# Path products summed by TensorE in five batches, and last-layer statistics made in the first two tile slots, in a four-layer graph network

## The chip, the cores and the metric

The kernel runs on one core of a Trainium2 chip, as one program. The metric is the device time of one execution in microseconds (us). Engines: PE (TensorE, matmul; PEld its weight loads), DVE (VectorE), ACT (ScalarE), POOL (GpSimd, which issues the indirect DMAs here), SP (which issues most other DMAs). Each engine has its own instruction stream, run by a sequencer of its own; semaphores order the streams.

## The reference, cut to what matters

There are N = 10000 nodes with 512 features, 5000 edges (`src`, `dst`, `edge_attr_512`), and four layers, each on `h = relu(layernorm(x))` or the like, with residuals. The change touches the third layer and the second half of the fourth:

```
# layer 2 (the third): 64 "paths" between 16 segments of 32 features
x1 = h[src].reshape(-1, 16, 32);  x2 = edge_attr.reshape(-1, 16, 32)
contrib  = path_coeffs[None, :, None] * x1[:, i1, :] * x2[:, i2, :]      # i1, i2, i3: path_indices columns
edge_out = zeros(E, 16, 32).at[:, i3, :].add(contrib)
x = x + zeros(N, 512).at[dst].add(edge_out.reshape(-1, 512))
# layer 3 (the fourth): messages along the edges (left out), and for every node
h = maximum(layernorm(x), 0)
x = x + prelu(messages + h @ folded weights)
```

The path indices are inputs: the kernel reads them at run time.

## The kernel before

**Path products** (`path_products`, from line 1696). Edges, sorted by destination, are padded to 40 tiles of 128 (a tile's edges lie on the 128 partitions); a group is four tiles (`GT`). The stage works in two halves of 20 tiles (`BT`). POOL gathers node rows into `h` (L1737) and edge attributes into `attr` (L1743), tile by tile, in the order rows of half 0, attributes of half 0, rows of half 1; the attributes of half 1 come when DVE is done with half 0, as there is one `attr` buffer. DVE clears the sums `o`, and makes for each group the layer norm's statistics and coefficients (`norm_statistics`, L761 and L765; `norm_coefficients`, L794 to L798), between which ACT takes a square root (`norm_root`, L779); ACT applies norm and relu in place (L1829). Then DVE runs a loop of 16 turns over the 64 paths, four paths a turn. The three indices of two paths are packed in one word, which DVE's sequencer loads into a register, checks against its bounds and divides (L1802 to L1805). For each path one instruction multiplies 20 tiles x 32 features of `h` by the coefficient and by as much of `attr` (L1807), and a second adds this `term` to the output segment of `o` (L1818):

```
v.wait_ge(accumulated, done + j + 1)
nc.vector.scalar_tensor_tensor(term[:, j], hv[:, :, DS(first, 1), :]..., coef[...], av[:, :, DS(second, 1), :]..., ALU.mult, ALU.mult)
...
v.wait_ge(multiplied, done + j + 1)
v.wait_ge(accumulated, done + j + TERMS)      # with a credit of 4: the add before this one
nc.vector.tensor_tensor(there, there, term[:, j], ALU.add)
```

Adds follow one another through `accumulated`, since two paths may share an output segment. After a half, PE sums the edges of equal destination within each tile (one 128x512 f32 matmul with the 0/1 matrix `same`, L1851), ACT copies the sums to `h` (L1839), and POOL adds them to the node table with indirect DMAs that accumulate (L1757); destinations that cross tiles are completed at the end (`keep_ends`, L864, L869, L874). A scatter must wait for every gather.

**Last layer** (`last_layer`). 20 groups of four tiles of 128 nodes (the last has three). Per group ACT normalizes (`last_h`, L2206), PE transposes (L2248), ACT and DVE split the result in a high and a low part (L2213, L2158), PE multiplies three products of the parts with the split weights (`product3`, L154 to L156: 12 matmuls a tile), DVE, ACT, DVE and POOL finish (L2177, L2234, L2188, L2136). `node_groups_two_ahead` calls each engine's `body(group, nxt, after)`: while PE multiplies `group`, tile by tile (a *slot*, k = 0 to 3), ACT, PE and DVE prepare the same tile of `nxt`, and DVE and ACT make the statistics and coefficients of `after`, the group two ahead: one tile's statistics in each slot (`measure`, L2153), and in slot k = 3 the aggregates (`norm_pool`, L773), ACT's root and the coefficients. SP loads four groups deep, each load after the store of the group whose buffer it takes.

Of the kernel before, what the change touches and what calls it, by code (L numbers as in the profile page):

```python
# [1690 lines left out]
BT = ET // 2  # L1691
TERMS = 4
BG = BT // GT


def path_products(nc, t, rows, edge_attr, paths, coeffs):


    with ExitStack() as ctx:
# [7 lines left out]

        h, attr, o = sb("h", [P, ET, D]), sb("attr", [P, BT, D]), sb("o", [P, BT, D])
        term = sb("term", [P, TERMS, BT, EXT])
        same = sb("same", [P, 2, GT, P])  # L1710
        coef, ids, code = sb("coef", [P, PATHS]), sb("ids", [1, PATHS, 3], I32), sb("code", [1, PATHS // 2], I32)
        code_f = sb("code_f", [1, 2, PATHS])
        psum = [ctx.enter_context(nc.psum_tensor(f"path_ps{i}", [P, D], F32)) for i in range(8)]
        norm = make_norm(nc, ctx, "pathn")
        cut = make_cut_sum(nc, ctx, 0, t.ends[0], "path_cut", psum[0])
        consts, coded_step = sem("consts"), sem("coded_step")
        ALL = 2 * BG
        gathered, attr_got, scattered = [sem(f"gathered{b}") for b in range(ALL)], sem("attr_got"), sem("scattered")
        relued, cleared, multiplied, accumulated = sem("relued"), sem("cleared"), sem("multiplied"), sem("accumulated")
        widened, summed, copied = sem("widened"), sem("summed"), sem("copied")  # L1720

        with nc.Block() as block:
            @block.sync
            def _(sp):
                sp.dma_start(coef[:], coeffs.rearrange("(o d) -> o d", o=1).to_broadcast([P, PATHS])).then_inc(consts, 16)
                sp.dma_start(ids[:].rearrange("o a b -> o (a b)"), paths.rearrange("(o a) b -> o (a b)", o=1)).then_inc(consts, 16)
                for g in range(ALL):
                    sp.wait_ge(copied, GT * (g + 1))
                    keep_ends(sp, cut, g, h[P - 1:P, g * GT:(g + 1) * GT, :])
                load_kept_ends(sp, cut)  # L1730

            @block.gpsimd
            def _(pl):
                def gather_rows(batch):
                    for k in range(BT):
                        col = batch * BT + k
# [3 lines left out]
                def gather_attr(batch):  # L1740
                    for k in range(BT):
                        col = batch * BT + k
                        nc.gpsimd.indirect_dma_start(out=attr[:, k, :], out_offset=None, in_=edge_attr,  # L1743
                                                     in_offset=bass.IndirectOffsetOnAxis(ap=t.eid[0][:, col:col + 1], axis=0)).then_inc(attr_got, 16)

                gather_rows(0)
                gather_attr(0)
                gather_rows(1)
                pl.wait_ge(accumulated, PATHS + TERMS)
                gather_attr(1)  # L1750
                for g in range(ALL):
                    pl.wait_ge(gathered[g], GT * 16)
                for batch in range(2):
                    for k in range(BT):
                        col = batch * BT + k
                        pl.wait_ge(copied, col + 1)
                        nc.gpsimd.indirect_dma_start(out=rows, out_offset=bass.IndirectOffsetOnAxis(ap=t.node[0][:, col:col + 1], axis=0),  # L1757
                                                     in_=h[:, col, :], in_offset=None, compute_op=ALU.add).then_inc(scattered, 16)
                pl.wait_ge(scattered, 16 * ET)
# [3 lines left out]
            def _(v):  # L1763
                norm_credit_vector(v, norm)
                v.sem_inc(accumulated, TERMS)
                v.wait_ge(consts, 32)

                nc.vector.tensor_scalar(code_f[:, 0], ids[:, :, 2], float(SEG), None, ALU.mult).then_inc(coded_step, 1)
                v.wait_ge(coded_step, 1)
                nc.vector.tensor_tensor(code_f[:, 1], code_f[:, 0], ids[:, :, 1], ALU.add).then_inc(coded_step, 1)  # L1770
                v.wait_ge(coded_step, 2)
                nc.vector.tensor_scalar(code_f[:, 0], code_f[:, 1], float(SEG), None, ALU.mult).then_inc(coded_step, 1)
                v.wait_ge(coded_step, 3)
                nc.vector.tensor_tensor(code_f[:, 1], code_f[:, 0], ids[:, :, 0], ALU.add).then_inc(coded_step, 1)
                v.wait_ge(coded_step, 4)
                pairs = code_f[:, 1].rearrange("o (a two) -> o a two", two=2)
                nc.vector.tensor_scalar(code_f[:, 0, 0:PATHS // 2], pairs[:, :, 1], float(SEG ** 3), None, ALU.mult).then_inc(coded_step, 1)
                v.wait_ge(coded_step, 5)
                nc.vector.tensor_tensor(code[:], code_f[:, 0, 0:PATHS // 2], pairs[:, :, 0], ALU.add).then_inc(coded_step, 1)
                v.wait_ge(coded_step, 6)  # L1780
                for batch in range(2):
                    if batch:
                        v.wait_ge(summed, BT)
                    hv, av, ov = (x.rearrange("p t (s k) -> p t s k", k=EXT) for x in (h[:, batch * BT:(batch + 1) * BT, :], attr[:], o[:]))
                    nc.vector.memset(o[:], 0.0).then_inc(cleared, 1)
                    for b in range(BG):
                        g = batch * BG + b
# [4 lines left out]
                    v.wait_ge(attr_got, BT * 16 * (batch + 1))  # L1792
                    v.wait_ge(cleared, batch + 1)
                    with v.Fori(0, PATHS // TERMS) as i:
                        path = TERMS * i
                        done = PATHS * batch + path
                        third = []

                        def multiply(j):

                            if j % 2 == 0:
                                word.append(v.value_load(code[0:1, DS(i * (TERMS // 2) + j // 2, 1)], min_val=0, max_val=SEG ** 6 - 1))  # L1802
                            own = word[-1] % SEG ** 3 if j % 2 == 0 else word[-1] // SEG ** 3
                            first, second = own % SEG, (own // SEG) % SEG
                            third.append(own // SEG ** 2)  # L1805
                            v.wait_ge(accumulated, done + j + 1)
                            nc.vector.scalar_tensor_tensor(term[:, j], hv[:, :, DS(first, 1), :].rearrange("p t o k -> p t (o k)"), coef[:, DS(path + j, 1)],  # L1807
                                                           av[:, :, DS(second, 1), :].rearrange("p t o k -> p t (o k)"), ALU.mult, ALU.mult).then_inc(multiplied, 1)

                        word = []  # L1810
                        multiply(0)
                        for j in range(TERMS):
                            if j + 1 < TERMS:
                                multiply(j + 1)
                            v.wait_ge(multiplied, done + j + 1)
                            v.wait_ge(accumulated, done + j + TERMS)
                            there = ov[:, :, DS(third[j], 1), :].rearrange("p t o k -> p t (o k)")
                            nc.vector.tensor_tensor(there, there, term[:, j], ALU.add).then_inc(accumulated, 1)  # L1818

            @block.scalar  # L1820
            def _(a):
                norm_credit_scalar(a, norm)
                for batch in range(2):
                    for b in range(BG):
                        g = batch * BG + b
# [5 lines left out]
                    a.wait_ge(accumulated, PATHS * (batch + 1) + TERMS)  # L1831
                    for b in range(BG):
                        g = batch * BG + b
# [3 lines left out]
                        for k in range(GT):  # L1837
                            a.wait_ge(summed, GT * g + k + 1)
                            nc.scalar.copy(h[:, g * GT + k, :], psum[4 * (g % 2) + k][:]).then_inc(copied, 1)  # L1839
# [3 lines left out]
            def _(pe):  # L1843
                for g in range(ALL):
                    if g % BG == 0:
                        pe.wait_ge(accumulated, PATHS * (g // BG + 1) + TERMS)
                    pe.wait_ge(widened, g + 1)
                    for k in range(GT):
                        if g >= 2:
                            pe.wait_ge(copied, GT * (g - 2) + k + 1)  # L1850
                        nc.tensor.matmul(psum[4 * (g % 2) + k][:], same[:, g % 2, k, :], o[:, (g % BG) * GT + k, :], start=True, stop=True).then_inc(summed, 1)  # L1851
# [476 lines left out]
```

## Time and profile before

| | |
|---|---|
| three runs | 3428.12 us median, 3424.88 to 3429.99 |
| the profiled execution | 3419.55 us, with a span of 3417.8 us |
| busy, share of the span | PE 70%, DVE 60%, ACT 35%, POOL 32% |
[...]
| path stage, first gather to last scatter's issue | 2318 to 2722 us |
| last layer | 3110 to 3418 us |

The span runs from the first to the last instruction of one execution. A timeline row gives start, duration, engine, line, operation, output and inputs, count, and in brackets the engine's idle time before it with what ended it ("issue": nothing that the profile shows). Rows of several instructions (x4) cover them with the gaps between. [...]

### The profile page before, as it was taken

What the parts mean: (1) busy time and instruction counts of PE and PEld (TensorE: products, weight loads), DVE (VectorE), ACT (ScalarE), POOL (GpSimd) and SP (SyncE); (2) the same over time, 40 slices, a digit from 0 to 9 for tenths busy, and PEclk for the clock granted to TensorE, in tenths of its full rate; (3) what the DMA queues carried; (4) which work ended last, traced back from release to release, by engine and by line L of the source; (5) the groups of instructions that cost most, each with busy time, mean ns of one, the idle gap of its engine ahead of it and who ended that gap; (6) DMA issues with size and microseconds to landing.
All of it is one profiled execution on the core that took longest, in us unless ns stands there. A gap on an engine that the chain in (4) does not pass through costs nothing. (4 is left out here: it accounts for less than half of the span.)

```text
span 3417.8 us, 37171 instructions
## 1 busy us (share of the span) xinstructions
PE 2390.3 (70%) x10715; PEld 1873.4 (55%) x10715; DVE 2061.2 (60%) x4489; ACT 1210.3 (35%) x1992; POOL 1082.2 (32%) x1099
## 2 busy tenths in 40 slices
PE   4475799997799995334599859990020249996998
PEld 3422688886688884332377627780000048874776
DVE  7524556565444444885588517775858357653776
ACT  2006344443333331665455421111030123443554
POOL 0133211110770001304232243226050357783333
PEclk9987899998899997656899979995565669998999
DMA  1127554552866663886677488886060456786664
GB/s 62 66 52 260 174 185 171 184 173 104 287 237 230 230 218 88 319 306 222 232 238 231 140 306 295 297 278 189 15 123 0 64 181 205 194 172 170 221 222 143
DMA packets 272492, 639.10 MB, mean 187 GB/s; under 512 B 52936, under 2 KB 56087, under 8 KB 259154
## 3 DMA queue, kind: packets, MB, share of 16 engines
q1 hardware_dynamic: 162096, 325.30, 27.2%
q0 software_dynamic: 69472, 189.41, 21.6%
q10 hardware_dynamic: 40800, 122.89, 9.3%
q8 instruction: 60, 0.98, 0.1%
q14 instruction: 64, 0.52, 0.0%
HBM read 383.81 MB, written 253.69 MB: 187 GB/s over the span
## 5 line engine op out<-in xcount | busy, mean ns | idle before, releaser
L1851 PE MATMUL path_ps<-path_o,path_same 128*128 128x512 f32 x80 | 41.6, 669 | 354.9 <-ACT path_same L1836 194.0
L154 PE MATMUL down_ps<-down_zh,down_wl 128*128 128x512 f32 (+1 forms) x640 | 250.1, 391 | 41.4 <-DVE down_zl L1363 41.4
L154 PE MATMUL gcn_rps<-gcn_wh,gcn_al 128*128 128x512 f32 x632 | 251.3, 398 | 10.2 <-DVE gcn_al L1593 10.1
L154 PE MATMUL up_yps<-up_ah,up_wl 128*128 128x512 f32 (+1 forms) x640 | 251.1, 392 | 1.4 <-DVE up_al L1104 1.4
L156 PE MATMUL down_ps<-down_zh,down_wh 128*128 128x512 f32 (+1 forms) x640 | 249.9, 390 | 0.0
L155 PE MATMUL down_ps<-down_zl,down_wh 128*128 128x512 f32 (+1 forms) x640 | 249.9, 390 | 0.0
L156 PE MATMUL up_yps<-up_ah,up_wh 128*128 128x512 f32 (+1 forms) x640 | 248.4, 388 | 0.0
L156 PE MATMUL gcn_rps<-gcn_wh,gcn_ah 128*128 128x512 f32 x632 | 247.0, 391 | 0.0
L155 PE MATMUL gcn_rps<-gcn_wl,gcn_ah 128*128 128x512 f32 x632 | 247.0, 391 | 0.0
L155 PE MATMUL up_yps<-up_al,up_wh 128*128 128x512 f32 (+1 forms) x640 | 246.2, 385 | 0.0
L1851 PEld LDWEIGHTS path_ps<-path_o,path_same 128*128 128x128 f32 x80 | 16.2, 214 | 379.9 <-DVE path_o L1818 346.6
L1356 DVE CAST down_zh<-down_z 128x512 fp32r<-128x512 f32 (+1 forms) x160 | 71.3, 446 | 241.9 <-PE down_ps L156 221.0
L1109 DVE BATCH_NORM_STATS2 stats<-up_y 128x512 f32 (+2 forms) x160 | 105.3, 677 | 152.0 <-ACT up_y L1153 152.0
L1641 ACT CAST gcn_ah<-gcn_tps 128x512 fp32r<-128x512 f32 x158 | 84.2, 596 | 285.5 <-PE gcn_tps L1674 285.1
L1562 POOL DMA_INDIRECT gcn_agg<-seg_a,gcn_index x158 | 151.0, 955 | 67.8 <-issue 35.9
L2136 POOL TENSOR_TENSOR last_out<-last_x,last_side 128x512 f32<-128x512 f32 x79 | 101.5, 1285 | 207.9 <-DVE last_side L2188 207.9
L1469 PE MATMUL out_ps<-ident,out_u 128*128 128x128 f32 x316 | 71.8, 421 | 132.1 <-ACT out_u L1440 132.1
L1153 ACT ACTIVATE up_y<-up_yps,up_bias 128x512 f32<-128x512 f32 (+1 forms) x160 | 104.0, 673 | 158.5 <-PE up_yps L156 149.4
L154 PEld LDWEIGHTS down_ps<-down_zh,down_wl 128*128 128x128 f32 x640 | 120.4, 188 | 69.7 <-issue 41.6
L1333 ACT ACTIVATE down_y<-down_ps,down_bias 128x512 f32<-128x512 f32 (+1 forms) x80 | 53.3, 679 | 259.7 <-PE down_ps L156 259.2
L1807 DVE SCALAR_TENSOR_TENSOR path_term<-path_h,path_coef,path_attr 128x640 f32 x128 | 110.2, 881 | 55.5 <-DVE path_o L1818 30.2
L1469 PEld LDWEIGHTS out_ps<-ident,out_u 128*128 128x128 f32 x316 | 64.3, 226 | 139.4 <-issue 80.9
(366 smaller groups left out, 6725.3 us busy)
## 6 DMA issues: line engine op xcount, KB each, us to landing
y<-up_y ACTq DMA_DIRECT2D x38, 1024.0 KB, 3.9
down_z<-y SPq DMA_DIRECT2D x19, 2048.0 KB
sides<-down_const SPq DMA_DIRECT2D x20, 1024.0 KB
seg_a<-gcnseg_out SPq DMA_DIRECT2D x20, 1024.0 KB, 5.9
up_x<-in_x SPq DMA_DIRECT2D x19, 1024.0 KB, 5.2
y<-down_y ACTq DMA_DIRECT2D x19, 1024.0 KB, 4.5
out_x<-in_x SPq DMA_DIRECT2D x19, 1024.0 KB, 7.9
out_u<-y SPq DMA_DIRECT2D x19, 1024.0 KB, 10.3
```

The lines of the kernel that those rows point to most:

```text
L154: nc.tensor.matmul(out, wl, ah, start=first, stop=False)
L155: nc.tensor.matmul(out, wh, al, start=False, stop=False)
L156: return nc.tensor.matmul(out, wh, ah, start=False, stop=last)
L1109: nc.vector.bn_stats(stats[:, m, DS(g, 1), :].rearrange("p o s -> p (o s)"), y[:, m, 0:(TAIL if tail else GR)]).then_inc(measured, 1)
L1153: nc.scalar.activation(y[:, m, 0:cols], y_ps[m % 4][:, 0:cols], ACT.Identity, bias=bias[:, 0, m:m + 1]).then_inc(biased, 1)
L1356: nc.vector.tensor_copy(zh[:, m, 0:cols], z[:, par, m, 0:cols]).then_inc(halved, 1)
L1469: mm = nc.tensor.transpose(psum[4 * par + k][:, c, :], u[:, slot, c, k * P:(k + 1) * P], t.ident[:])
L1562: nc.gpsimd.indirect_dma_start(out=agg[:, par, k, :], out_offset=None, in_=t.seg_in, in_offset=bass.IndirectOffsetOnAxis(ap=index[:, par, ...
L1641: nc.scalar.copy(ah[:, par, k], turn_ps[k][:]).then_inc(halved, 1)
L1807: nc.vector.scalar_tensor_tensor(term[:, j], hv[:, :, DS(first, 1), :].rearrange("p t o k -> p t (o k)"), coef[:, DS(path + j, 1)], av[:, ...
L1851: nc.tensor.matmul(psum[4 * (g % 2) + k][:], same[:, g % 2, k, :], o[:, (g % BG) * GT + k, :], start=True, stop=True).then_inc(summed, 1)
L2136: nc.gpsimd.tensor_tensor(out[:, par, k, :], x[:, slot, k, :], side[:, slot, k, :], ALU.add).then_inc(finished, 1)
```

## The change

Two parts. **In `path_products`** the two halves become five batches of eight tiles (`BT = 8`), and the loop over paths is written out. The index words are replaced by two tables of ready offsets, made by two DVE instructions; DVE's sequencer loads four offsets for two paths, PE's four for four paths, both without a bounds check. DVE only multiplies (128 x 256 elements an instruction) into one of eight `term` buffers; PE adds each `term` to its output segment in PSUM by a matmul with the identity. All eight banks hold the sums (16 segments x 8 tiles x 32), opened and closed in each batch by matmuls with a row of zeros; ACT and DVE copy four banks each to `o`, and PE's segment sums follow into the same banks. Coefficients of two batches are made ahead, those of a batch after that between the batches; `attr` has two buffers; scatters and attribute gathers alternate on POOL, a gather from the third batch on waiting for the products two batches before; `apply` on ACT makes, per group, the root, a wait for the coefficients, and norm and relu. **In `last_layer`** DVE makes two tiles' statistics in each of slots 0 and 1, and aggregates, root and coefficients come in slot 2.

```diff
-BT = ET // 2
-TERMS = 4
-BG = BT // GT
+BT = 8
+BATCHES = ET // BT
+TERMS = 8
...
             def _(pl):
...
+                for batch in range(2):
+                    gather_rows(batch)
+                    gather_attr(batch)
+                for batch in range(2, BATCHES):
+                    gather_rows(batch)
+                gather_attr(2)
+                for g in range(EG):
+                    pl.wait_ge(gathered[g], GT * 16)
+                for batch in range(BATCHES):
+                    scatter(batch)
+                    if batch + 3 < BATCHES:
+                        gather_attr(batch + 3)
...
             def _(v):
...
+                nc.vector.tensor_scalar(pair_at[:], ids[:, :, 0:2], float(EXT), None, ALU.mult).then_inc(pairs_listed, 1)
+                nc.vector.tensor_scalar(sum_at[:], ids[:, :, 2], float(BT * EXT), None, ALU.mult).then_inc(sums_listed, 1)
...
+                def products(batch):
+                    first_col = batch * BT
                     v.wait_ge(relued, BT * (batch + 1))
+                    v.wait_ge(attr_got[batch % 2], BT * 16 * (batch // 2 + 1))
+                    for n in range(PATHS):
+                        done = PATHS * batch + n
+                        if n % 2 == 0:
+                            _, at = nc.values_load_multi_w_load_instructions(pair_at[0:1, n:n + 2, :]..., engines=[mybir.EngineType.DVE],
+                                                                             min_val=0, max_val=D - EXT, skip_runtime_bounds_check_because="path indices are below SEG")
+                        one, two = at[2 * (n % 2)], at[2 * (n % 2) + 1]
+                        if done >= TERMS:
+                            v.wait_ge(accumulated, done - TERMS + 1)
+                        nc.vector.scalar_tensor_tensor(term[:, done % TERMS, :]..., h[:, first_col:first_col + BT, DS(one, EXT)],
+                                                       coef[:, n:n + 1], attr[:, batch % 2, :, DS(two, EXT)], ALU.mult, ALU.mult).then_inc(multiplied, 1)
+
+                coefficients(0)
+                coefficients(1)
+                for batch in range(BATCHES):
+                    products(batch)
+                    if batch:
+                        v.wait_ge(summed, BT * batch)
+                    for n in range(4, 8):
+                        v.wait_ge(closed, 8 * batch + n + 1)
+                        nc.vector.tensor_copy(o_bank(n), bank(n)).then_inc(taken_v, 1)
+                    if batch + 2 < BATCHES:
+                        coefficients(batch + 2)
...
             def _(a):
...
+                apply(0)
+                apply(1)
+                for batch in range(BATCHES):
...
+                    for n in range(4):
+                        a.wait_ge(closed, 8 * batch + n + 1)
+                        nc.scalar.copy(o_bank(n), bank(n)).then_inc(taken_a, 1)
+                    for k in range(BT):
+                        col = batch * BT + k
+                        a.wait_ge(summed, col + 1)
+                        nc.scalar.copy(h[:, col, :], bank(k)).then_inc(copied, 1)
+                    if batch + 2 < BATCHES:
+                        apply(batch + 2)
...
             def _(pe):
...
+                for batch in range(BATCHES):
+                    for n in range(8):
+                        if batch:
+                            pe.wait_ge(copied, BT * (batch - 1) + n + 1)
+                        nc.tensor.matmul(bank(n), nothing_row[:, 0:P], nothing_row[:], start=True, stop=False)
+                    for n in range(PATHS):
+                        done = PATHS * batch + n
+                        if n % 4 == 0:
+                            _, at = nc.values_load_multi_w_load_instructions(sum_at[0:1, n:n + 4], engines=[mybir.EngineType.PE], ...)
+                        pe.wait_ge(multiplied, done + 1)
+                        nc.tensor.matmul(total[:, DS(at[n % 4], BT * EXT)], t.ident[:], term[:, done % TERMS, :], start=False, stop=False).then_inc(accumulated, 1)
+                    for n in range(8):
+                        nc.tensor.matmul(bank(n), nothing_row[:, 0:P], nothing_row[:], start=False, stop=True).then_inc(closed, 1)
+                    pe.wait_ge(taken_a, 4 * (batch + 1))
+                    pe.wait_ge(taken_v, 4 * (batch + 1))
+                    for k in range(BT):
+                        g = (batch * BT + k) // GT
+                        pe.wait_ge(widened, g + 1)
+                        nc.tensor.matmul(bank(k), same[:, g % 2, k % GT, :], o[:, :, k, :], start=True, stop=True).then_inc(summed, 1)
...
-                        if after and k < tiles_of(after[5]):
-                            measure(after, k)
-                        if after and k == GT - 1:
+                        for n in range(2 * k, 2 * k + 2):
+                            if after and n < tiles_of(after[5]):
+                                measure(after, n)
+                        if after and k == 2:
                             norm_pool(nc, v, norm, after[0], after[1], tiles_of(after[5]))
                         if nxt and k < tiles_of(nxt[5]):
                             lower(nxt, k)
-                        if after and k == GT - 1:
+                        if after and k == 2:
                             norm_coefficients(nc, v, norm, after[0], after[1], tiles_of(after[5]))
...
-                        if after and k == GT - 1:
+                        if after and k == 2:
                             root(after)
```

## Rows read from the trace of the kernel before

**Rows 1.** Busy time by stretch: start:end, length, PE, PEld, DVE, ACT, POOL, clock, DMA, GB/s.
```profile
2372.00:2495.00 123.00, 0.00 (x0) 0.00 (x0) 102.25 (x128) 0.20 (x1) 20.59 (x17) 0.50 0.14 40
2495.00:2558.00 63.00, 20.40 (x40) 7.98 (x40) 27.67 (x71) 30.26 (x50) 50.24 (x40) 0.69 0.88 162
3110.00:3418.00 308.00, 259.71 (x1264) 210.10 (x1264) 227.25 (x516) 149.00 (x257) 101.54 (x79) 0.96 0.59 200
```

**Rows 2.** Timeline of POOL and DVE at the path stage's start: start us, us, instruction.
```profile
2318.42 0.94 POOL L1737 DMA_INDIRECT path_h<-x,other  x1 [41.32 <-POOLq L1512]
2337.19 2.46 DVE L761 BATCH_NORM_STATS2 pathn_stats<-path_h 128x6 f32<-128x512 f32 x4
2341.65 2.46 DVE L761 BATCH_NORM_STATS2 pathn_stats<-path_h 128x6 f32<-128x512 f32 x4
2367.20 0.95 POOL L1743 DMA_INDIRECT path_attr<-in_edge_attr,eid  x1 [0.30 <-issue]
2372.57 1.68 DVE L1807 SCALAR_TENSOR_TENSOR path_term<-path_h,path_coef,path_attr 128x640 f32 x2 [17.46 <-issue]
```

**Rows 3.** Timeline of DVE over one turn of four paths.
```profile
2480.34 1.68 DVE L1807 SCALAR_TENSOR_TENSOR path_term<-path_h,path_coef,path_attr 128x640 f32 x2 [0.91 <-DVE path_o L1818]
2481.94 0.82 DVE L1818 TENSOR_TENSOR path_o<-path_o,path_term 128x640 f32 x1
2482.93 0.88 DVE L1807 SCALAR_TENSOR_TENSOR path_term<-path_h,path_coef,path_attr 128x640 f32 x1 [0.17 <-DVE path_o L1818]
...
2486.28 0.83 DVE L1818 TENSOR_TENSOR path_o<-path_o,path_term 128x640 f32 x1 [0.20 <-DVE path_o L1818]
2488.00 1.68 DVE L1807 SCALAR_TENSOR_TENSOR path_term<-path_h,path_coef,path_attr 128x640 f32 x2 [0.89 <-DVE path_o L1818]
```

**Rows 4.** Groups by line: shapes, count | busy us, mean ns | idle before.
```profile
L1807 DVE SCALAR_TENSOR_TENSOR path_term<-path_h,path_coef,path_attr 128x640 f32 x128 | 110.2, 881 | 55.5 <-DVE path_o L1818 30.2 <-issue 23.0
L1839 ACT COPY path_h<-path_ps 128x512 f32<-128x512 f32 x40 | 23.4, 586 | 25.1 <-PE path_ps L1851 25.1
...
L420 DVE SCALAR_TENSOR_TENSOR scratch<-sort_ps,hot_lo 128x128 f32<-128x128 f32 x80 | 22.9, 291 | 12.6 <-PE sort_ps L448 11.2 <-DVE scratch L420 0.6 <-DVE tabs L413 0.5
```

**Rows 5.** Busy time by stretch, around the segment sums (columns as in Rows 1).
```profile
2505.00:2521.00 16.00, 12.15 (x27) 4.50 (x25) 0.00 (x0) 9.40 (x17) 12.28 (x13) 1.00 0.71 208
```

**Rows 6.** Timeline of PE, segment sums of the second half.
```profile
2681.62 6.43 PE L1851 MATMUL path_ps<-path_o,path_same 128*128 128x512 f32 x8 [160.89 <-DVE path_o L1818]
2689.24 3.70 PE L1851 MATMUL path_ps<-path_o,path_same 128*128 128x512 f32 x8 [1.19 <-ACT path_same L1836]
```

**Rows 7.** Timeline of POOL at the path stage's end.
```profile
2684.57 1.55 POOL L1757 DMA_INDIRECT x<-path_h,node  x1 [127.41 <-ACT path_h L1839]
...
2719.96 1.56 POOL L1757 DMA_INDIRECT x<-path_h,node  x1 [0.30 <-issue]
```

**Rows 8.** Timeline of PE, DVE and ACT in the last layer, around one group's end.
```profile
3230.29 0.70 DVE L2177 TENSOR_TENSOR last_rps<-last_side,last_rps 128x512 f32<-128x512 f32 x1 [0.65 <-PE last_rps L156]
3230.89 0.69 DVE L2153 BATCH_NORM_STATS2 lastn_stats<-last_x 128x6 f32<-128x512 f32 x1
3233.68 0.74 DVE L2188 SCALAR_TENSOR_TENSOR last_side<-last_bend,last_rest,last_rps 128x512 f32<-128x512 f32 x1
3233.87 0.81 ACT L2206 ACTIVATE last_h<-last_x,lastn_shift,lastn_scale 128x512 f32<-128x512 f32 x1 [0.94 <-DVE lastn_shift L798]
3234.81 0.65 PE L2248 MATMUL last_tps<-ident,last_h 128*128 128x128 f32 x4 [1.37 <-ACT last_h L2206]
3238.07 0.60 PE L2248 MATMUL last_tps<-ident,last_h 128*128 128x128 f32 x4
3249.22 0.65 PE L2248 MATMUL last_tps<-ident,last_h 128*128 128x128 f32 x4 [1.39 <-ACT last_h L2206]
```

**Rows 9.** Waits of PE in the last layer: us in total, times, longest.
```profile
PE last_tps L2248 <- ACT last_h L2206: 23.9, 18, 1.7
```

**Rows 10.** DMA issues in the last layer: KB each, median us to landing.
```profile
last_x<-x SPq DMA_DIRECT2D x11, 1024.0 KB, 7.8
```

More of the change, by code:

```diff
@@ L1706, in sem, with bank, o_bank @@
             return nc.alloc_semaphore(f"path_{what}")
-        h, attr, o = sb("h", [P, ET, D]), sb("attr", [P, BT, D]), sb("o", [P, BT, D])
-        term = sb("term", [P, TERMS, BT, EXT])
+        h, attr, o = sb("h", [P, ET, D]), sb("attr", [P, 2, BT, D]), sb("o", [P, SEG, BT, EXT])
+        term = sb("term", [P, TERMS, BT * EXT])
         same = sb("same", [P, 2, GT, P])
-        coef, ids, code = sb("coef", [P, PATHS]), sb("ids", [1, PATHS, 3], I32), sb("code", [1, PATHS // 2], I32)
-        code_f = sb("code_f", [1, 2, PATHS])
-        psum = [ctx.enter_context(nc.psum_tensor(f"path_ps{i}", [P, D], F32)) for i in range(8)]
+        coef, ids = sb("coef", [P, PATHS]), sb("ids", [1, PATHS, 3], I32)
+        pair_at, sum_at = sb("pair_at", [1, PATHS, 2], I32), sb("sum_at", [1, PATHS], I32)
+        nothing_row = sb("nothing_row", [1, D], BF16)
+        total = ctx.enter_context(nc.psum_tensor("path_total", [P, SEG * BT * EXT], F32))
         norm = make_norm(nc, ctx, "pathn")
[L1715 to L1720, printed above, removed]
+        cut = make_cut_sum(nc, ctx, 0, t.ends[0], "path_cut", total[:, 0:D])
+        consts, pairs_listed, sums_listed, blank = sem("consts"), sem("pairs_listed"), sem("sums_listed"), sem("blank")
+        gathered, attr_got, scattered = [sem(f"gathered{g}") for g in range(EG)], [sem(f"attr_got{p}") for p in range(2)], sem("scattered")
+        relued, multiplied, accumulated = sem("relued"), sem("multiplied"), sem("accumulated")
+        closed, taken_a, taken_v, widened, summed, copied = (sem(s) for s in ("closed", "taken_a", "taken_v", "widened", "summed", "copied"))
+        def bank(n):
+            return total[:, n * D:(n + 1) * D]
+        def o_bank(n):
+            return o[:, 2 * n:2 * n + 2].rearrange("p s t k -> p (s t k)")
         with nc.Block() as block:
@@ L1734, in gather_rows @@
                 def gather_rows(batch):
-                    for k in range(BT):
-                        col = batch * BT + k
+                    for col in range(batch * BT, (batch + 1) * BT):
                         nc.gpsimd.indirect_dma_start(out=h[:, col, :], out_offset=None, in_=rows,
@@ L1740, in gather_attr, with scatter @@
                 def gather_attr(batch):
+                    if batch >= 2:
+                        pl.wait_ge(multiplied, PATHS * (batch - 1))
                     for k in range(BT):
                         col = batch * BT + k
[L1743 to L1755, printed above, removed]
+                        nc.gpsimd.indirect_dma_start(out=attr[:, batch % 2, k, :], out_offset=None, in_=edge_attr,
+                                                     in_offset=bass.IndirectOffsetOnAxis(ap=t.eid[0][:, col:col + 1], axis=0)).then_inc(attr_got[batch % 2], 16)
+                def scatter(batch):
+                    for col in range(batch * BT, (batch + 1) * BT):
                         pl.wait_ge(copied, col + 1)
@@ L1758, in _ @@
                                                      in_=h[:, col, :], in_offset=None, compute_op=ALU.add).then_inc(scattered, 16)
+                for batch in range(2):
[4 more added lines that the diff above has]
+                gather_attr(2)
+                for g in range(EG):
+                    pl.wait_ge(gathered[g], GT * 16)
[3 more added lines that the diff above has]
+                        gather_attr(batch + 3)
                 pl.wait_ge(scattered, 16 * ET)
@@ L1764, in _, with coefficients @@
                 norm_credit_vector(v, norm)
-                v.sem_inc(accumulated, TERMS)
+                nc.vector.memset(nothing_row[:], 0.0).then_inc(blank, 1)
                 v.wait_ge(consts, 32)
[L1768 to L1787, printed above, removed]
+                nc.vector.tensor_scalar(pair_at[:], ids[:, :, 0:2], float(EXT), None, ALU.mult).then_inc(pairs_listed, 1)
+                nc.vector.tensor_scalar(sum_at[:], ids[:, :, 2], float(BT * EXT), None, ALU.mult).then_inc(sums_listed, 1)
+                v.wait_ge(pairs_listed, 1)
+                def coefficients(batch):
+                    for g in (2 * batch, 2 * batch + 1):
                         v.wait_ge(gathered[g], GT * 16)
@@ L1790, in _ @@
                         norm_coefficients(nc, v, norm, g, g % 2, GT)
+                def products(batch):
+                    first_col = batch * BT
                     v.wait_ge(relued, BT * (batch + 1))
[L1792 to L1818, printed above, removed]
@@ new lines, in products @@
+                    v.wait_ge(attr_got[batch % 2], BT * 16 * (batch // 2 + 1))
+                    for n in range(PATHS):
+                        done = PATHS * batch + n
+                        if n % 2 == 0:
+                            _, at = nc.values_load_multi_w_load_instructions(pair_at[0:1, n:n + 2, :].rearrange("o a b -> o (a b)"), engines=[mybir.EngineType.DVE],
+                                                                             min_val=0, max_val=D - EXT, skip_runtime_bounds_check_because="path indices are below SEG")
+                        one, two = at[2 * (n % 2)], at[2 * (n % 2) + 1]
+                        if done >= TERMS:
+                            v.wait_ge(accumulated, done - TERMS + 1)
+                        nc.vector.scalar_tensor_tensor(term[:, done % TERMS, :].rearrange("p (t k) -> p t k", k=EXT), h[:, first_col:first_col + BT, DS(one, EXT)],
+                                                       coef[:, n:n + 1], attr[:, batch % 2, :, DS(two, EXT)], ALU.mult, ALU.mult).then_inc(multiplied, 1)
@@ L1822, in _, with apply @@
                 norm_credit_scalar(a, norm)
-                for batch in range(2):
-                    for b in range(BG):
-                        g = batch * BG + b
+                def apply(batch):
+                    for g in (2 * batch, 2 * batch + 1):
                         norm_root(nc, a, norm, t, g, g % 2, GT)
@@ L1830, in _ @@
                                                  scale=norm.scale[:, g % 2, k:k + 1]).then_inc(relued, 1)
-                    a.wait_ge(accumulated, PATHS * (batch + 1) + TERMS)
-                    for b in range(BG):
-                        g = batch * BG + b
+                apply(0)
+                apply(1)
+                for batch in range(BATCHES):
+                    for g in (2 * batch, 2 * batch + 1):
                         if g >= 2:
@@ L1836, in _ @@
                         nc.scalar.copy(same[:, g % 2], t.same[0][:, g * GT:(g + 1) * GT, :]).then_inc(widened, 1)
-                        for k in range(GT):
-                            a.wait_ge(summed, GT * g + k + 1)
-                            nc.scalar.copy(h[:, g * GT + k, :], psum[4 * (g % 2) + k][:]).then_inc(copied, 1)
+                    for n in range(4):
[7 more added lines that the diff above has]
+                        apply(batch + 2)
                 take_cut_sum(nc, a, cut)
@@ L1843, in _ @@
             def _(pe):
[L1844 to L1851, printed above, removed]
+                pe.wait_ge(blank, 1)
+                pe.wait_ge(sums_listed, 1)
+                for batch in range(BATCHES):
[6 more added lines that the diff above has]
+                        if n % 4 == 0:
+                            _, at = nc.values_load_multi_w_load_instructions(sum_at[0:1, n:n + 4], engines=[mybir.EngineType.PE], min_val=0, max_val=(SEG - 1) * BT * EXT,
+                                                                             skip_runtime_bounds_check_because="path indices are below SEG")
+                        pe.wait_ge(multiplied, done + 1)
[8 more added lines that the diff above has]
+                        nc.tensor.matmul(bank(k), same[:, g % 2, k % GT, :], o[:, :, k, :], start=True, stop=True).then_inc(summed, 1)
                 pe.wait_ge(copied, ET)
```

1 line of the change is left out of this document (removed).

## The prediction

> **What bounds the kernel now.** I read the busy slices first: no engine is at its limit over the span, so the two stages that the diff touches are read by themselves. The busy time by stretch shows what the path stage is: in the 123 us of a half's products PE does nothing, ACT and POOL next to nothing, and DVE alone is busy; between the two halves stand 63 us without a product [rows 1]. So DVE's order bounds the stage. The timeline says how. A turn of four paths takes 7.66 us (2480.34 to 2488.00), of which the eight 128x640 operations could take 6.2; the rest is idle time after the turn's end and inside it, where DVE's own sequencer fetches an index word and waits for the add before [rows 3]. In the last layer PE is the bound: it is busy 260 of 308 us at a granted clock of 0.96 [rows 1], and the waits give one cause of idle time, 18 waits for ACT's `last_h` [rows 9], one for each group that has a group two ahead.
>
> **Part 1, the start of the products.** Before, 40 gathers at 1.25 us stand ahead of the first product: the last issue ends at 2368.15, the product starts at 2372.57 [rows 2]. Of these 4.4 us I give 1.5 to the first index word (below) and 2.9 to landing. After, 24 gathers do (rows, attributes, rows of 8): 2318.42 + 23 x 1.25 + 0.95 + 2.9 = 2351.0, then one group's statistics, 4.46 us from one group's start to the next [rows 2], and a first index load of 1.0: 2356.5. **-16.1 us.** Clearing `o` and coding the indices go too, beside the gathers: nothing.
>
> **Part 2, one product.** 128 products of 128x640 become 320 of 128x256, and the adds go to PE. DVE: 881 ns at 640 columns and 291 ns at 128 [rows 4] give 0.44 at 256; two in a row start 0.80 apart instead of 0.88 [rows 3], so 0.40 each. PE: four 128x512 f32 matmuls take 3.70 us [rows 6], 0.46 for 256 columns at full clock. Neither is the limit I expect; DVE's index loads are. No row shows a load of four words. The nearest is the load of one: DVE's second add of a turn can't be dispatched before the first product's end (2480.34 + 0.88, plus a hand-over), some 2481.4, and the next product, with an index word to load, check and take apart, starts at 2482.93 [rows 3]: 1.5 us at most. A hand-over with its register work and dispatch takes 0.20 in all (the row at 2486.28) [rows 3], so the six or so other instructions of that path are worth 0.4 to 0.6, and the load about 0.9. Without check and division, with two products per load: 0.9 + 2 x 0.13 = 1.16 per pair, **P = 0.58 us** a product, as DVE's arithmetic (0.80 a pair) runs beside it. Bounds: 0.46 (PE's own) and 0.78 (1.55 a pair, the whole old path). PE's sequencer loads four sums per four products, 0.9 + 4 x 0.3 = 2.1, or 0.53: under DVE's, and eight `term` buffers lie between the two.
>
> [...]
>
> **Part 3, between batches.** After a batch's last product: PE's last matmul 0.5; eight closing matmuls of 512 columns, of which twelve and four transposes fit in 3.26 us [rows 8], so under 0.25 each; four copies of `o` banks each on ACT and DVE, 0.6 each [rows 4], beside the closing: 4.5 in all. Then PE's eight segment sums at 0.9 (7.2) and ACT's last copy: 12.5. Only then does ACT come to the square root of the next batch but one, so DVE, with its statistics long made, waits: root and coefficients 1.5, a whole second group 4.5, an index load 0.9. That makes **19 us** a batch for the first three. The fourth has no coefficients left: DVE runs eight products ahead, PE opens its banks at 13, and I take 10. After the fifth the first scatter can go 6.3 us after the last product (4.5, one sum, one copy). From the first product to the first scatter of the last batch: 320P + 3 x 19 + 10 + 6.3 = 320P + 73.3; with 0.58, 258.9. Before, to the second half's first scatter: 2684.57 - 2372.57 = 312.0 [rows 2, 7]. **-53.1 us.**
>
> **Part 4, the last scatters.** Twenty issues follow each other at 1.86 (2684.57 to 2721.52) [rows 7]; now eight, 14.9. **-22.1 us.** The other 32 and the attribute gathers of batches 2 to 4 (24 x 1.25) are issued during products, at most 25 us of POOL per batch of some 56; POOL waits there for `multiplied` and `copied` in the order in which they come. If that cover were gone, a batch would cost its excess over 56, which no row suggests. The edges' kept ends ride on SP as before.
>
> Path stage: -16.1 - 53.1 - 22.1 = -91.3; as a formula, 320P - 276.9.
>
> **Part 5, the last layer.** Now the fourth tile's slot holds statistics, aggregates and coefficients in a row: the fourth statistics start at 3230.89, ACT gets the shift at 3233.87, PE's transposes start at 3234.81 after 1.37 idle; a slot without this takes 3.26, this one 4.7 (3249.22 - 3238.07 = 3 slots and the stall) [rows 8]. 18 stalls of 1.5 are 27 us. After, coefficients come a slot (3.2) earlier, so ACT has the shift before it wants it. What is late next is DVE: two statistics of 0.6 in each of slots 0 and 1, where it idles 0.65 today; slot 2 takes 0.6 + 2.2 (3231.5 to 3233.68) + 0.65, or 3.4 against PE's 3.2, and slot 3 drops to 1.9 [rows 8]. So it just fits, and I take **-25 us**, between -27 and 0. A group then takes 12.9 us instead of 14.4; `last_x` lands 7.8 us after its issue [rows 10], and its statistics come some 11 us after it: covered.
>
> **Sum.** -91.3 - 25 = -116.3. The profiled execution took 3419.55 us, which gives 3303. It lies 8.6 us under the median of the runs shown, 3428.12; the same difference there gives **3312**.
>
> **The rivals.** (a) The loads are cheap and PE is the bound, P = 0.46: 320 x 0.46 - 276.9 - 25 = -154.7, 3273. [...] Against it: 1.5 us for one word. (b) The last layer gives nothing, because DVE's fuller slots hand each stall to the next slot: -91.3, 3337. For it: 0.05 us of margin; against it: slot 3 has 1.3 to spare. (c) **Slower:** a load is paid per register, in DVE's sequencer, in the path of every pair. Four at 0.9 and 0.26 make 3.86 a pair, P = 1.93: 320 x 1.93 - 276.9 - 25 = +316, 3744. It decides from 0.94 a product, or 1.6 us for four registers; below that the kernel is still faster. [...]
>
> **How the numbers follow.** Forecast, P from 0.50 to 0.78 with the last layer's gain: 0.52, own range 3286 to 3376. (a) 0.22, (b) 0.11, (c) 0.09, (d) 0.04, a mixture near zero 0.02. Faster are the forecast, (a), (b): 0.85, and part of (c) below its point: 0.86. Within 0.2%, about what a measurement of this kernel can tell from no change, 0.03; slower 0.11. The range 3255 to 3385 leaves out (c), (d) and a little of (a).
>
> **What would show it.** Right: products 0.58 apart on DVE with idle time put down to issue, not to `path_total`; PE at full clock within a batch; 19 us between the batches with DVE waiting for ACT's root; first product near 2356; eight scatters at the end; no PE wait for `last_h` and groups of 12.9 us. Wrong: products 0.9 or more apart, PE's clock near half in the products, or stalls in the last layer's slot 2 or 3.

## The result and the profile after

The changed kernel takes 3279.96 us (median of 4 runs) against 3426.5 for the kernel before, 4 runs on the same chip: a ratio of 0.9574, 95% interval 0.9556 to 0.9592, or -146.5 us. The forecast was 3312, -116; rival (a), 3273, came nearer. The profiled execution of after took 3284.88 us (span 3283.2), the slowest of its four runs, while that of before was faster than its median; so the two traces lie 134.7 us apart, and stage sums below go by the traces.

The page: engines over the span (busy us, share, instructions), then two groups of instructions (shapes, count, busy us, mean ns, idle time before).
```profile
PE 2571.4 (78%) x11435; PEld 2017.2 (61%) x11435; DVE 1987.3 (61%) x4567; ACT 1218.0 (37%) x2012; POOL 1087.5 (33%) x1099
...
L1863 PE MATMUL path_total<-path_term,ident 128*128 128x256 f32 x640 | 149.4, 398 | 49.9 <-DVE path_term L1803 49.9
...
L1803 DVE SCALAR_TENSOR_TENSOR path_term<-path_h,path_coef,path_attr 128x256 f32 x320 | 134.9, 480 | 16.6 <-PE path_total L1863 12.6
```
320 products stand where 128 stood [rows 4], each add is two PE records, and DVE's idle time before a product is now put down to PE's `path_total`. The forecast had wanted it put down to issue, that is, to index loads. The granted clock, over the span, is 0.892 on average where it was 0.865.

Busy time by stretch, first two batches, products and the gaps after them (columns as in [rows 1]):
```profile
2310.00:2359.00 49.00, 7.70 (x27) 4.09 (x25) 19.35 (x65) 10.68 (x17) 28.44 (x30) 0.57 0.62 187
2359.00:2388.00 29.00, 28.37 (x119) 24.57 (x120) 27.15 (x64) 3.25 (x6) 22.43 (x22) 0.90 0.69 199
2388.00:2411.00 23.00, 15.54 (x43) 6.81 (x41) 10.36 (x33) 10.72 (x19) 17.95 (x17) 0.74 0.78 189
2411.00:2440.00 29.00, 28.52 (x121) 24.74 (x122) 26.56 (x64) 3.38 (x6) 6.75 (x5) 0.91 0.36 47
...
2359.00:2364.00 5.00, 4.37 (x10) 3.54 (x11) 4.89 (x12) 3.25 (x6) 4.04 (x4) 0.50 0.60 187
2364.00:2388.00 24.00, 24.00 (x110) 21.02 (x109) 22.26 (x53) 0.00 (x0) 18.38 (x19) 0.98 0.71 201
```
PE, idle through the products before [rows 1], is now busy 28.4 of 29 us of a batch, DVE 27.2. The granted clock is 0.90 there; the last two rows part the first batch: 0.50 in its first 5 us, which follow 32 us without work for PE, and 0.98 from then on.

Timeline of DVE over the first batch and the gap behind it:
```profile
2358.95 5.10 DVE L1803 SCALAR_TENSOR_TENSOR path_term<-path_h,path_coef,path_attr 128x256 f32 x12 [0.70 <-issue]
...
2367.08 20.36 DVE L1803 SCALAR_TENSOR_TENSOR path_term<-path_h,path_coef,path_attr 128x256 f32 x48 [0.40 <-PE path_total L1863]
2391.41 2.48 DVE L1814 COPY path_o<-path_total 128x512 f32<-128x512 f32 x4 [3.97 <-PE path_total L1865]
...
2396.78 0.38 DVE L765 BATCH_NORM_AGGREGATE pathn_mv<-pathn_stats 128x2 f32<-128x6 f32 x4 [0.50 <-DVE pathn_stats L761]
2404.54 0.18 DVE L794 RECIPROCAL pathn_scale<-pathn_root 128x4 f32<-128x4 f32 x1 [7.39 <-ACT pathn_root L779]
...
2547.85 3.25 DVE L1803 SCALAR_TENSOR_TENSOR path_term<-path_h,path_coef,path_attr 128x256 f32 x8
2559.47 0.92 DVE L1803 SCALAR_TENSOR_TENSOR path_term<-path_h,path_coef,path_attr 128x256 f32 x2 [8.37 <-PE path_total L1863]
```
48 products in 20.36 us are 0.42 each; eight that PE doesn't hold back (2547.85) take 3.25, or 0.40. Behind the batch come two waits: 3.97 us until PE has closed the first of the four banks that DVE copies, 7.39 us for ACT's square root.

PE, from its first add on, and ACT in that gap:
```profile
2359.63 30.56 PE L1863 MATMUL path_total<-path_term,ident 128*128 128x256 f32 x128 [31.99 <-DVE path_term L1803]
2390.13 1.90 PE L1865 MATMUL path_total<-path_nothing_row 1*128 1x512 bf16 x8
2394.00 9.69 PE L1871 MATMUL path_total<-path_o,path_same 128*128 128x512 f32 x16 [1.98 <-issue]
2403.62 1.90 PE L1856 MATMUL path_total<-path_nothing_row 1*128 1x512 bf16 x8
```
```profile
2390.55 2.05 ACT L1839 COPY path_o<-path_total 128x512 f32<-128x512 f32 x4 [28.30 <-PE path_total L1865]
2396.08 0.59 ACT L1843 COPY path_h<-path_total 128x512 f32<-128x512 f32 x1 [3.48 <-PE path_total L1871]
...
2403.73 0.59 ACT L1843 COPY path_h<-path_total 128x512 f32<-128x512 f32 x1 [0.27 <-PE path_total L1871]
2404.21 0.30 ACT L779 ACTIVATE pathn_root<-pathn_mv,eps 128x4 f32<-128x4 f32 x1
```
DVE's last product ended at 2387.4; PE closes banks only from 2390.13, because terms still stand before it, and the first bank that DVE takes is the fifth of the eight that PE closes. PE's sums start 6.6 us after that last product. ACT's root could go at 2397.2, when DVE's aggregates are made, but stands behind all eight sum copies until 2404.21.

POOL at the stage's two ends, answering [rows 2] and [rows 7], and PE's waits in the last layer, answering [rows 9]:
```profile
2321.46 0.95 POOL L1744 DMA_INDIRECT path_h<-x,other  x1 [42.08 <-POOLq L1512]
...
2593.31 1.55 POOL L1758 DMA_INDIRECT x<-path_h,node  x1 [28.49 <-ACT path_h L1843]
...
2606.34 1.56 POOL L1758 DMA_INDIRECT x<-path_h,node  x1 [0.30 <-issue]
2612.16 1.45 POOL L874 DMA_INDIRECT x<-path_cut_ends,cut_node  x1 [4.27 <-DMA x<-path_h,node]
```
```profile
PE last_tps L2269 <- ACT last_h L2227: 24.1, 1, 24.1
...
3017.77 3.68 PE L2269 MATMUL last_tps<-ident,last_h 128*128 128x128 f32 x16 [24.06 <-ACT last_h L2227]
```
The rows of the kernel before that answer to the last one of POOL and to the two of PE:
```profile
2725.63 1.44 POOL L874 DMA_INDIRECT x<-path_cut_ends,cut_node  x1 [4.12 <-DMA x<-path_h,node]
...
PE last_tps L2248 <- ACT last_h L2206: 47.9, 19, 24.0
...
3124.76 3.28 PE L2248 MATMUL last_tps<-ident,last_h 128*128 128x128 f32 x16 [24.01 <-ACT last_h L2206]
```
First gather to first product is 37.5 us where 54.2 were; first product to the last batch's first scatter 234.4 where 312.0 were; from there to the scatter of the cut nodes (destinations that cross tiles), which ends the stage, 18.9 where 41.1 were. The path stage is 116.5 us shorter (forecast 91.3). The 18 waits of [rows 9] are gone; the one wait left, at the layer's start, stood there before too (24.0 us), beside those 18. From its first transposes to the end it takes 265.4 us for 293.0, -27.6 (forecast 25). Together -144.1. The traces also show +3.0 us ahead of the path stage and +6.5 in the message stage, whose code is the same; that makes the spans' -134.6. The trace of e6 (below) has the first (+2.7) but hardly the second (+1.5), that of e3 the second (+5.7) but not the first (-2.1); their cause stays open.

### The profile page after: what moved, and what is told of

Its sections match the earlier page's. It is cut to its first block and busy times, and to the rows that moved or that the text cites. A ratio compares the mean times of both kernels' runs of the same rounds, so it can differ in the third digit from the quotient of the medians.

```text
span 3283.2 us, 38598 instructions
## 1 busy us (share of the span) xinstructions
PE 2571.4 (78%) x11435; PEld 2017.2 (61%) x11435; DVE 1987.3 (61%) x4567; ACT 1218.0 (37%) x2012; POOL 1087.5 (33%) x1099
## 3 DMA queue, kind: packets, MB, share of 16 engines
q1 hardware_dynamic: 162096, 325.30, 28.2%
q0 software_dynamic: 69472, 189.41, 22.5%
## 5 line engine op out<-in xcount | busy, mean ns | idle before, releaser
L1863 PE MATMUL path_total<-path_term,ident 128*128 128x256 f32 x640 | 149.4, 398 | 49.9 <-DVE path_term L1803 49.9
L1863 PEld LDWEIGHTS path_total<-path_term,ident 128*128 128x128 f32 x640 | 128.3, 201 | 71.8 <-issue 52.6
L1803 DVE SCALAR_TENSOR_TENSOR path_term<-path_h,path_coef,path_attr 128x256 f32 x320 | 134.9, 480 | 16.6 <-PE path_total L1863 12.6
```

Source lines behind the costliest of these rows:

```text
L1803: nc.vector.scalar_tensor_tensor(term[:, done % TERMS, :].rearrange("p (t k) -> p t k", k=EXT), h[:, first_col:first_col + BT, DS(one, EXT ...
L1863: nc.tensor.matmul(total[:, DS(at[n % 4], BT * EXT)], t.ident[:], term[:, done % TERMS, :], start=False, stop=False).then_inc(accumulated, 1)
```

## The experiments

Each was timed beside the kernel before on its chip; differences "to after" compare ratios.

**The run-time checks back** (e1)
```
- ..., min_val=0, max_val=D - EXT, skip_runtime_bounds_check_because=...)   # DVE; the same for PE
+ ..., min_val=0, max_val=D - EXT)
```


> The changed kernel with the run-time bounds checks back on all index loads (four checks per pair of products on DVE, four per four products on PE). Theory A (the load of four offsets is cheap, some 0.45 us, and the old path of 1.5 us from one dispatch to the next product was mostly check and division): a check costs about 0.3 us, so a pair takes 0.45 + 4 x 0.3 + 0.26 = 1.9 us on DVE's sequencer, 0.95 a product instead of 0.44: 320 x 0.5 = 160 us slower than the changed kernel, about 3440. Theory B (the checks are ordinary register work of about 0.06 us each): 0.95 a pair, 0.48 a product, at most 12 us slower, about 3292.

3428.07 us, ratio 1.0004 (0.9993 to 1.0015): the whole gain is gone. As the last layer's part is still in it, the path stage alone is now longer than before: 437.0 us from first gather to the cut nodes' scatter, for 407.2. Timeline of DVE at the first products, whose term buffers are all free:
```profile
2363.11 0.88 DVE L1803 SCALAR_TENSOR_TENSOR path_term<-path_h,path_coef,path_attr 128x256 f32 x2 [1.85 <-ACT path_h L1827]
2364.92 0.88 DVE L1803 SCALAR_TENSOR_TENSOR path_term<-path_h,path_coef,path_attr 128x256 f32 x2 [0.93 <-issue]
2366.70 0.88 DVE L1803 SCALAR_TENSOR_TENSOR path_term<-path_h,path_coef,path_attr 128x256 f32 x2 [0.91 <-issue]
```
A pair takes 1.80 us instead of 0.80, with nothing to wait for: so four checks add at least 1.0 us, 0.25 each. They have no rows of their own: what the load, the checks and the dispatches cost DVE shows only as the 0.91 to 0.93 us of idle time put down to issue. At 0.90 a product the kernel is level with before; the prediction had put that point at 0.94.

**One load per index** (e2)
```
- at = load(pair_at[0:1, n:n + 2, :])             # every other product, four registers
+ one, two = (load(pair_at[0:1, n, c:c + 1])[0] for c in range(2))
```


> The changed kernel with each of DVE's offsets loaded by a load of its own: four loads of one register per pair of products instead of one load of four. Theory A (a load is paid per instruction, about 0.45 us whatever it fetches): 4 x 0.45 + 0.26 = 2.06 us a pair, 1.03 a product, 320 x 0.59 = 190 us slower than the changed kernel, about 3470. Theory C (a load is paid per register, 0.1 each): 0.7 a pair, still under DVE's arithmetic of 0.80, no change, 3280. My prediction's price of 0.9 a load would give 3.9 a pair, 1.93 a product and 3755.

3413.41 us, ratio 0.9956 (0.9943 to 0.9969). Timeline of DVE:
```profile
2364.40 0.48 DVE L1801 SCALAR_TENSOR_TENSOR path_term<-path_h,path_coef,path_attr 128x256 f32 x1 [0.35 <-issue]
2365.22 0.48 DVE L1801 SCALAR_TENSOR_TENSOR path_term<-path_h,path_coef,path_attr 128x256 f32 x1 [0.34 <-issue]
```
0.82 us a product for two loads and one dispatch, so a load of one register takes at most 0.41. With 0.13 for the dispatch, the prediction's figure, which no run shows by itself, it is an estimate of 0.35; the 0.45 expected was too much. Four by one load and two dispatches fit into 0.80, as e7's first batch shows, 64 products 0.40 apart. So rival (c)'s price per register is wrong, four times 0.35 would not fit; and so is the forecast's 0.9 for one load.

**No index loads** (e3)
```
- one, two = at[2 * (n % 2)], at[2 * (n % 2) + 1]
+ one, two = EXT * (7 * n % SEG), EXT * ((5 * n + 3) % SEG)     # PE's sums: BT * EXT * (11 * n % SEG)
```


> The changed kernel with made-up constant offsets in place of the path indices, so DVE and PE load none (what is left out: reading the indices). Theory A (PE's f32 matmul of 0.43 us is the bound and the loads lie beside the arithmetic): products stay 0.43 to 0.44 apart, time within 5 us of the changed kernel. Theory D (DVE's loads still set the pace): products 0.40 apart on DVE, 10 to 15 us faster.

3276.44 us, ratio 0.9563 (0.9547 to 0.9578), the same as after. Timeline of DVE:
```profile
2360.09 21.63 DVE L1800 SCALAR_TENSOR_TENSOR path_term<-path_h,path_coef,path_attr 128x256 f32<-128x256 f32 x50 [0.23 <-PE path_total L1857]
2385.87 2.48 DVE L1811 COPY path_o<-path_total 128x512 f32<-128x512 f32 x4 [4.15 <-PE path_total L1859]
```
0.43 a product still. The indices are left out here, and nothing is gained: the loads are hidden.

**The last layer's part alone, on the kernel before** (e4): the hunks with `measure(after, n)` and `k == 2`.

> The kernel before with the last-layer part of the change alone. If the 18 stalls go and nothing takes their place: 25 to 28 us faster than before, about 3400, no wait of PE for last_h after the first group, groups 12.8 us apart. If the stalls only move to other slots: within 5 us of before. The rest of the change (about 117 us) then belongs to the path stage.

3395.72 us, ratio 0.9911 (0.9895 to 0.9928), -28.8 by medians. Waits of PE in its last layer:
```profile
PE last_tps L2249 <- ACT last_h L2207: 24.4, 1, 24.4
```
The stalls go with no other edit made, and don't move to other slots: rival (b) is refuted.

**Four term buffers** (e5)
```
- TERMS = 8
+ TERMS = 4
```


> The changed kernel with four term buffers instead of eight. If PE is the bound of the products and ends a batch as many products behind DVE as there are buffers (8 x 0.43 = 3.4 us, the 4 us that DVE waits for the first closed bank), four buffers take 1.7 us off each of the five batch ends: about 8 us faster than the changed kernel, 3272, with DVE's wait before the bank copies down from 4.0 to 2.3 us. If the backlog is not what stands there: no change within 3 us. If four buffers are too few for the hand-over between DVE and PE: products further apart than 0.44 and slower, 0.02 us more a product being 6 us.

3279.78 us, ratio 0.957 (0.9553 to 0.9588), no change. Timeline of DVE over the first batch:
```profile
2358.86 1.67 DVE L1803 SCALAR_TENSOR_TENSOR path_term<-path_h,path_coef,path_attr 128x256 f32 x4 [0.70 <-issue]
2360.86 0.48 DVE L1803 SCALAR_TENSOR_TENSOR path_term<-path_h,path_coef,path_attr 128x256 f32 x1 [0.32 <-PE path_total L1863]
2361.71 0.48 DVE L1803 SCALAR_TENSOR_TENSOR path_term<-path_h,path_coef,path_attr 128x256 f32 x1 [0.37 <-PE path_total L1863]
...
2391.81 2.49 DVE L1814 COPY path_o<-path_total 128x512 f32<-128x512 f32 x4 [2.24 <-PE path_total L1865]
```
```profile
2359.48 31.11 PE L1863 MATMUL path_total<-path_term,ident 128*128 128x256 f32 x128 [32.19 <-DVE path_term L1803]
```
The wait for the bank falls from 3.97 to 2.24, as intended, but DVE now waits at the start, a product every 0.85 us, while PE is granted 0.50 (2359 to 2364 us; 0.97 from then to 2388). The eight buffers had covered that stretch. PE takes 31.1 us for its 128 records where it took 30.6: the backlog at the end was work that PE had to do anyway, and the 8 us expected do not come.

**The roots between the sum copies** (e6)
```
+ if batch + 2 < BATCHES and k in (0, 4):       # ACT's loop over the eight sum copies
+     g = 2 * batch + 4 + k // 4
+     norm_root(nc, a, norm, t, g, g % 2, GT)   # and no longer in apply(batch + 2)
```


> The changed kernel with ACT taking the square roots of the batch two ahead between its copies of the segment sums (before the first and before the fifth) instead of behind all eight. If the gap between batches is set by DVE's wait for that root (7 us in each of the first three gaps), DVE ends its coefficients before PE has opened its banks again, and PE's chain (sums, ACT copies, opening) becomes the gap's end: 6 us less in three gaps, 18 us faster than the changed kernel, 3262. If the sums and copies set the gap anyway: under 5 us.

3258.4 us, ratio 0.9516 (0.9498 to 0.9534): some 20 us less than after, with e8 the fastest kernel here. Timeline of DVE:
```profile
2390.51 2.48 DVE L1814 COPY path_o<-path_total 128x512 f32<-128x512 f32 x4 [3.97 <-PE path_total L1869]
2396.61 0.18 DVE L794 RECIPROCAL pathn_scale<-pathn_root 128x4 f32<-128x4 f32 x1 [0.36 <-ACT pathn_root L779]
...
2402.72 3.65 DVE L1803 SCALAR_TENSOR_TENSOR path_term<-path_h,path_coef,path_attr 128x256 f32 x9 [0.48 <-issue]
```
The wait for the root is 0.36 instead of 7.39; products start again 16.2 us after the last, not 23.4. Three such gaps (16.2, 14.8 and 16.2 us for 23.4, 22.5 and 23.4) are the gain.

**Adds of one record** (e7): `term` and a copy of `ident` as fp32r, the format of the high and low parts in the last layer (`last_ah`, `last_al`), so that an add is one PE record where it was two (320 for 640).

> [...] If PE is the bound: products 0.40 to 0.41 apart instead of 0.435 (DVE's arithmetic), 320 x 0.03 = 10 us, and the backlog of 3.4 us at each of five batch ends goes, 17 us more: about 25 us faster than the changed kernel, 3255. If DVE's arithmetic or loads set the pace: no backlog to remove, within 5 us.

3272.07 us, ratio 0.9541 (0.9515 to 0.9566), some 11 us less than after by ratios and 8 by medians, with intervals that overlap (after's is 0.9556 to 0.9592); 25 were expected. Timeline of DVE, then PE's closing matmuls behind the first batch and the busy time of the first two:
```profile
2361.95 25.42 DVE L1804 SCALAR_TENSOR_TENSOR path_term<-path_h,path_coef,path_attr 128x256 fp32r x64 [0.70 <-issue]
2390.36 2.48 DVE L1815 COPY path_o<-path_total 128x512 f32<-128x512 f32 x4 [2.99 <-PE path_total L1866]
```
```profile
2388.02 3.59 PE L1866 MATMUL path_total<-path_nothing_row 1*128 1x512 bf16 x8
...
2362.00:2387.00 25.00, 24.43 (x62) 17.72 (x62) 25.00 (x64) 3.25 (x6) 24.09 (x4) 0.50 0.16 46
2410.00:2435.00 25.00, 24.97 (x64) 17.83 (x65) 24.15 (x62) 2.23 (x4) 24.36 (x3) 0.50 0.13 36
```
With half the records on PE, three of the five batches go through DVE in 25.4 us, 0.40 a product, without a wait: PE had been the bound. (The third and the fifth batch have short breaks put down to issue; their cause stays open.) But in the products of all five batches PE was granted 0.50. The backlog is gone, as PE starts to close banks 0.65 us after DVE's last product and not 2.7, but its eight closing matmuls take 3.59 us at a granted clock of 0.50, for 1.90 at 1.00 in after, and DVE waits for the fifth. So little of the wait behind the batch goes (2.99 for 3.97).

**Four buffers and the roots** (e8): both edits above.

> Four term buffers and the early roots together. If both gains are real and lie at different places (the end of a batch's products, and the wait for the root): their sum, about 26 us faster than the changed kernel, 3254. If the gap has a floor of its own that either reaches: no more than the larger of the two, 18 us.

3260.95 us, ratio 0.9521 (0.9503 to 0.9539): e6 alone. The buffers add nothing, as in e5.

## Why the prediction was right or wrong

Sign and range held, and the mechanism in all but the products and the gaps between them. The start (-16.7 for -16.1), the last scatters (-22.2 for -22.1) and the last layer (-27.6 for -25) came within 3 us, and what hides the other 32 scatters is there: once its products have begun, DVE waits for no gather. The fifth part's own sum had slot 2 at 3.4 us against PE's 3.2 and called that a fit; that nothing stalls there (PE's slots are 3.2 apart in the traces of after and e4) is more than the sum could promise. No run tries the adds on PE, the five batches and the two `attr` buffers one by one; the start and the last scatters are read from the trace alone.

The step that failed is the second part's "and the load about 0.9". The path of 1.5 us in [rows 3] was split by giving the visible register work, check and division among it, 0.4 to 0.6 and the load the rest. It was the other way round: a load of one takes some 0.35, by the estimate under e2, four by one load lie hidden under DVE's 0.80 a pair (e3), and the check that the change drops costs 0.25 or more (e1). What is left of the 1.5, some 0.9 at most, is then arithmetic and hand-over; no run parts these. The forecast's 0.13 for a dispatch on DVE, and its 0.3 for one on PE, no row and no run shows by itself; e7 shows the load and two dispatches to fit into 0.80 a pair, e2 two loads and one dispatch to take 0.82. So index loads never set the pace; PE's adds do. The five batches take 140.8 us of products (28.5, 28.2, 28.4, 28.1 and, without the wait in it, 27.6), P = 0.44 for 0.58: -44.8. That was rival (a), with its 0.46.

The third part's gaps were too short, in part for the same reason. Without the products, first product to last batch's first scatter leaves 93.6 us (23.4, 22.5, 23.4, then 14.8 with its wait of 8.4, then 9.5 to the scatter) where 73.3 were forecast: +20.3. I let PE end one matmul behind DVE; with PE the slower one, a backlog of terms stands there, and DVE gets its first bank 4.0 us after it is done. In the first gap PE's sums so start 6.6 us after the last product for the forecast's 4.5. Then the eight sums take 9.7 for the 7.2 of the sum, in a stretch with a granted clock of 0.74; [rows 6] had shown such a start, and the forecast left it out of its gaps. The wait for ACT's root ends the gap, as forecast, though the statistics are made in the gap and not long before it. -44.8 and +20.3 make -24.5, the path stage's distance from the forecast of -91.3 but for a rest of 0.7. That two misses of opposite sign stand in the sum is luck, and brings the forecast nearer. Rival (a)'s 3273 is near in part by luck too: it has the right pace, but the same short gaps.

Rivals: (c)'s turning point of 0.94 was near (0.90, e1) and its price wrong. (d) has PE wait for DVE between any two products, stay at half the clock and become the bound at 0.9 us a product, and the sums of four gaps take 7 us more each: 3442 us. It is refuted for this kernel (granted clock 0.90 to 1.00 in its product stretches, 0.50 in the first 5 us of the first batch), but e7 shows half of it: 0.50 in all products, though DVE and not PE sets the pace there (0.40). That PE kept 1.00 in [rows 5], busy in bursts for 12.15 of 16 us, was no safe ground against (d): e7's first stretch shows it busy 24.4 of 25 us at 0.50. (b) fell with e4.

## What to carry to other kernels

A register that holds an index has several prices (here some 0.35 us for the load, by the estimate under e2, and 0.25 or more for the check; the arithmetic was not parted). A long path in the trace does not say which, and fetching several indices at once without a check took this one out of sight. Work moved to an idle engine can make that engine the next bound, as PE became here (busy 28.4 of 29 us of a batch). The wait at the hand-over behind it was then its remaining work, and the number of buffers only moved that wait (e5). Look, in a gap between stages, for a small instruction (here a root of 0.3 us) that stands behind a queue it doesn't need: moving it was worth 20 us more.

## What was not expected of the hardware

With half the records for each add PE stayed at a granted clock of 0.50 in the products of every batch (e7), where with two records it was granted 0.98 after 5 us of the first. The 24.4 of 25 us that e7's rows call busy do not mean that PE was the bound: an add's record is 0.575 us long there (the median of 320) while they follow each other 0.40 apart, so neighbouring records overlap in the rows; DVE made the terms 0.40 us apart without a wait; and at the same granted clock an add of two records took 0.85 (e5). A bounds check of a register cost DVE's sequencer 0.25 us or more (e1), and loading one some 0.35, by the estimate under e2.
